# A four-layer graph network on one core: bias sums on VectorE, two element-wise steps by pieces of columns, and part of a table's zero fill held back

### What is the reference?

```python
h = relu(layernorm(x)); x = x + batch_norm(h + sparse_attention(h))       # layer 0
h = relu(layernorm(x)); x = x + sage2(relu(sage1(h)))                     # layer 1
#   sage(h) = mean_over_edges(h[src]) @ Wl.T + h @ Wr.T + b
h = relu(layernorm(x)); x = x + gelu(batch_norm(gcn(h) + b)) + h          # layer 2
h = relu(layernorm(x)); x = x + edge_attention(h, edge_attr) @ Wo + bo    # layer 3
#   edge_attention: softmax over the edges of a node, logits + edge_attr[e, head]
```

### What does the change do?

The sums of x and layer 1's second bias go from GpSimd to VectorE, behind the ten masks that it makes in `z1_vector`. Layer 0's batch norm is applied in three pieces of columns (417, 417, 416), on ScalarE and VectorE, and TensorE waits, block by block, only for the pieces that the block lies in. The Gelu and the residual of the last feature tile of layer 2 go by the same pieces, with the same waits in the turn that follows; the residual of an earlier tile is run one unit after the statistics of its tile rather than two units later still (behind the next tile's scale and shift). SyncE issues seven of the twelve fills as before, and the other five once all ten windows of counts are stored.

```diff
@@ -295,7 +295,7 @@
         h0 = vn
         FILLS = 96
         FILL = TABLE_ROWS * HEADS // 128 // FILLS
-        FILL_DMAS = 12
+        FILL_DMAS, FILLS_EARLY = 12, 7
         zeros = view(Mem.zeros, FILL)
 
         def load_x(queue, dest, part):
@@ -711,6 +711,8 @@
 
         def count_sync(sp):
             for j in range(FILL_DMAS):
+                if j == FILLS_EARLY:
+                    sp.wait_ge(s_cev, NB)
                 zero_table(sp, j)
 
         def count_gpsimd(pool):
@@ -1180,7 +1182,9 @@
             act.wait_ge(s_bn0, KT)
             nc.scalar.activation(sd[:, 0:KT], mv[:, 0:KT, 1], ACT.Sqrt, bias=epst[:, :]).then_inc(s_bn0r, 1)
             act.wait_ge(s_bn0s, 4)
-            nc.scalar.activation(aT[:, 0, :], aT[:, 0, :], ACT.Identity, bias=shift0[:, 0:1], scale=scale0[:, 0:1]).then_inc(s_bn0a, 1)
+            for c0, cn in CHUNKS:
+                piece = aT[:, 0, c0:c0 + cn]
+                nc.scalar.activation(piece, piece, ACT.Identity, bias=shift0[:, 0:1], scale=scale0[:, 0:1]).then_inc(s_bn0a, 1)
             act.wait_ge(s_most, 2)
             found = act.value_load(many[0:1, :], min_val=0, max_val=EDGES)
             with act.If(found < MANY):
@@ -1200,14 +1204,22 @@
             dve.wait_ge(s_bn0s, 3)
             nc.vector.tensor_tensor(shift0, bn0s[:, 1, :], nmr[:, 0:KT], ALU.subtract).then_inc(s_bn0s, 1)
             dve.wait_ge(s_bn0s, 4)
-            for m in range(1, KT):
-                nc.vector.tensor_scalar(aT[:, m, :], aT[:, m, :], scale0[:, m:m + 1], shift0[:, m:m + 1],
-                                        ALU.mult, ALU.add).then_inc(s_bn0d, 1)
-
-        def turned_block(source, banks=4, first=0):
+            for c0, cn in CHUNKS:
+                for m in range(1, KT):
+                    piece = aT[:, m, c0:c0 + cn]
+                    nc.vector.tensor_scalar(piece, piece, scale0[:, m:m + 1], shift0[:, m:m + 1],
+                                            ALU.mult, ALU.add).then_inc(s_bn0d, 1)
+
+        def columns_ready(i):
+
+            return next(n for n, (c0, cn) in enumerate(CHUNKS, 1) if (i + 1) * B <= c0 + cn)
+
+        def turned_block(source, banks=4, first=0, until=None):
 
             def produce_into(signal, emptied):
                 def produce(pe, i):
+                    if until and (i == 0 or columns_ready(i) > columns_ready(i - 1)):
+                        until(pe, columns_ready(i))
                     if i >= banks:
                         pe.wait_ge(emptied, i - banks + 1)
                     for k in range(KT):
@@ -1234,21 +1246,17 @@
         s_rc, s_b2add = sem("reciprocals"), sem("x_plus_b2")
         s_dt, s_dc = sem("dinv_turned"), sem("dinv_copied")
         s_x1p, s_x1 = sem("x1_part"), sem("x1")
+        def bn0_applied(pe, pieces):
+            pe.wait_ge(s_bn0a, pieces)
+            pe.wait_ge(s_bn0d, pieces * (KT - 1))
+
         ln1_v, ln1_s, ln1_pe, ln1_done, h1_turned = norm_and_turn(
             "ln1", xn, hn, add_bank(s_x1p, s_x1, xn, xld, reloaded=True, banks=2, first=4),
-            turned_block(aT, banks=2, first=4)(s_x1p, s_x1), turn_banks=(6, 2))
+            turned_block(aT, banks=2, first=4, until=bn0_applied)(s_x1p, s_x1), turn_banks=(6, 2))
         rest1 = [vn[:, i, :] for i in range(NB)]
         sp1 = split("h1", hn, rest1)
         g1 = gather("mean1", hn, rest1, sp1[2:], store_mean)
-        def sage1_gpsimd(pool):
-            pool.wait_ge(s_b2, 16)
-            pool.wait_ge(*h1_turned)
-            for i in range(NB):
-                nc.gpsimd.tensor_tensor(xn[:, i, :], xn[:, i, :], b2B, ALU.add).then_inc(s_b2add, 1)
-
         def sage1_tensor(pe):
-            pe.wait_ge(s_bn0a, 1)
-            pe.wait_ge(s_bn0d, KT - 1)
             ln1_pe(pe, beside=g1[4])
             pe.wait_ge(s_x1, NB)
             pe.wait_ge(*h1_turned)
@@ -1313,7 +1321,9 @@
                 if i >= 2:
                     dve.wait_ge(s_msaved[i % 2], 16 * (i // 2))
                 nc.vector.tensor_scalar(made_masks[i % 2], counts[:, i, :], 0.0, EMPTY, ALU.is_le, ALU.mult).then_inc(s_mmade, 1)
-
+            dve.wait_ge(s_b2, 16)
+            for i in range(NB):
+                nc.vector.tensor_tensor(xn[:, i, :], xn[:, i, :], b2B, ALU.add).then_inc(s_b2add, 1)
 
         def z1_tensor(pe):
             pe.wait_ge(s_wl[0], 16)
@@ -1438,13 +1448,16 @@
                 act.wait_ge(s_gag, m + 1)
                 nc.scalar.activation(sd[:, m:m + 1], mv[:, m, 1:2], ACT.Sqrt, bias=epst[:, :]).then_inc(s_grt, 1)
                 act.wait_ge(s_gin, 4 * m + 4)
-                nc.scalar.activation(aT[:, m, :], aT[:, m, :], ACT.Gelu, bias=shift2[:, m:m + 1],
-                                     scale=scale2[:, m:m + 1]).then_inc(s_gel, 1)
+                for c0, cn in CHUNKS if m == KT - 1 else ((0, N),):
+                    piece = aT[:, m, c0:c0 + cn]
+                    nc.scalar.activation(piece, piece, ACT.Gelu, bias=shift2[:, m:m + 1], scale=scale2[:, m:m + 1]).then_inc(s_gel, 1)
 
         def gcn_vector(dve):
             def residual(m):
-                dve.wait_ge(s_gel, m + 1)
-                nc.vector.tensor_tensor(aT[:, m, :], aT[:, m, :], hT[:, m, :], ALU.add).then_inc(s_res, 1)
+                for n, (c0, cn) in enumerate(CHUNKS if m == KT - 1 else ((0, N),)):
+                    piece = aT[:, m, c0:c0 + cn]
+                    dve.wait_ge(s_gel, m + n + 1)
+                    nc.vector.tensor_tensor(piece, piece, hT[:, m, c0:c0 + cn], ALU.add).then_inc(s_res, 1)
 
             g3_ready, g3_done = g3[2], g3[3]
             for u, (m, c0, cn) in enumerate(MC):
@@ -1468,8 +1481,8 @@
                     nc.vector.tensor_tensor(nmr[:, one], mv[:, m, 0:1], scale2[:, one], ALU.mult).then_inc(s_gin, 1)
                     dve.wait_ge(s_gin, 4 * m + 3)
                     nc.vector.tensor_tensor(shift2[:, one], par2s[:, 2, one], nmr[:, one], ALU.subtract).then_inc(s_gin, 1)
-                    if m >= 1:
-                        residual(m - 1)
+                elif u % 3 == 0 and m >= 1:
+                    residual(m - 1)
             residual(KT - 1)
 
 
@@ -1495,8 +1508,11 @@
         bo3B = view(Mem.cntB + D, D, p=B)
         s_b3, s_bo, s_xs, s_bq = sem("b3_loaded"), sem("x_plus_bo"), sem("x_saved_sem"), sem("negated_bq")
         s_x3p, s_x3 = sem("x3_part"), sem("x3")
+        def residual_added(pe, pieces):
+            pe.wait_ge(s_res, KT - 1 + pieces)
+
         ln3_v, ln3_s, ln3_pe, ln3_done, h3_turned = norm_and_turn(
-            "ln3", xn, hn, add_bank(s_x3p, s_x3, xn, xn, banks=2), turned_block(aT, banks=2)(s_x3p, s_x3), turn_banks=(2, 2))
+            "ln3", xn, hn, add_bank(s_x3p, s_x3, xn, xn, banks=2), turned_block(aT, banks=2, until=residual_added)(s_x3p, s_x3), turn_banks=(2, 2))
 
         def store_qk3(e, u, bank):
             m, c0, cn = MC[u % 12]
@@ -1534,7 +1550,6 @@
                 nc.gpsimd.tensor_tensor(xn[:, i, :], xn[:, i, :], bo3B, ALU.add).then_inc(s_bo, 1)
 
         def qkv3_tensor(pe):
-            pe.wait_ge(s_res, KT)
             pe.wait_ge(s_w3[2], 16)
             ln3_pe(pe, lambda pe, j: v3[0](pe, only=j))
             pe.wait_ge(s_w3[1], 16)
@@ -1844,7 +1859,6 @@
             def _(pool):
                 ln0_gpsimd(pool)
                 count_gpsimd(pool)
-                sage1_gpsimd(pool)
                 qkv3_gpsimd(pool)
                 attend3_gpsimd(pool)
 
```

### What does the profiler show before the change?

How to read it: one execution, slowest core, us unless ns; L and a number is a source line. 1 busy time by engine, 2 the same in 40 slices (tenths; PEclk the granted TensorE clock), 3 DMA queues, 4 the chain that set the end, 5 groups by cost and what they waited for, 6 DMA issues and landing times. The chain is left out here.

```text
span 1356.6 us, 19393 instructions
## 1 busy us (share of the span) xinstructions
PE 1259.3 (93%) x7776; PEld 724.0 (53%) x7776; DVE 838.6 (62%) x1374; ACT 626.6 (46%) x997; POOL 553.5 (41%) x246
## 2 busy tenths in 40 slices
PE   5999989999999699999957999969999999999998
PEld 3566763333333445555523444544556777777775
DVE  6897976899999691205002226363118888888885
ACT  5115878999998410010001111142016666666664
POOL 0000000588888788587881000003004444444443
PEclk9999999999999699999988999969999999999999
DMA  7579999411111411313110003071108777777750
GB/s 207 194 214 343 343 339 335 114 3 3 3 3 4 103 3 4 88 10 65 4 4 0 0 0 109 1 158 34 42 13 201 173 176 170 174 194 175 173 133 24
DMA packets 103928, 147.08 MB, mean 108 GB/s; under 512 B 72985, under 2 KB 73615, under 8 KB 101297
## 3 DMA queue, kind: packets, MB, share of 16 engines
q1 hardware_dynamic: 32911, 144.35, 37.8%
q0 software_dynamic: 70720, 1.06, 5.2%
q10 hardware_dynamic: 195, 0.27, 0.1%
HBM read 86.24 MB, written 59.05 MB: 107 GB/s over the span
## 5 line engine op out<-in xcount | busy, mean ns | idle before, releaser
L677 POOL DMA_INDIRECT edge_weights<-mem x170 | 375.8, 2210 | 325.7 <-issue 291.0
L415 PE MATMUL ps<-mem 128*128 128x417 f32 (+2 forms) x816 | 316.0, 543 | 4.5 <-DMA mem<-in_wk 3.4
L1632 POOL TENSOR_TENSOR mem<-mem 125x1250 f32<-125x1250 f32 x40 | 150.6, 3765 | 242.0 <-ACT mem L1724 242.0
L415 PEld LDWEIGHTS ps<-mem 128*128 128x128 f32 (+1 forms) x816 | 153.5, 191 | 143.2 <-issue 139.3
L492 PE MATMUL ps<-mem 125*128 125x417 bf16 (+1 forms) x1040 | 194.1, 348 | 4.0 <-DVE mem L1379 1.6
L1724 ACT ACTIVATE mem<-mem 125x1250 f32<-125x1250 f32 x80 | 108.3, 1353 | 113.2 <-DVE mem L1768 113.1
L492 PEld LDWEIGHTS ps<-mem 125*128 125x128 bf16 x1040 | 100.6, 97 | 97.7 <-issue 3.5
L1768 DVE CUSTOM_DVE_ANT_0 mem<-ps,mem 125x1251 f32<-125x1251 f32 x80 | 113.7, 1459 | 42.8 <-PE ps L1644 28.8
L1129 DVE SCALAR_TENSOR_TENSOR mem<-mem 125x834 f32<-125x834 f32 (+1 forms) x120 | 118.8, 1015 | 19.5 <-ACT mem L1040 18.7
L1048 ACT ACTIVATE mem<-ps,mem 125x834 f32<-125x834 f32 (+1 forms) x120 | 108.7, 964 | 9.9 <-PE ps L934 9.6
L1040 ACT ACTIVATE mem<-mem 125x834 f32<-125x834 f32 (+1 forms) x120 | 112.8, 1000 | 0.0
(11 more groups left out here) (165 smaller groups left out, 1414.0 us busy)
## 6 DMA issues: line engine op xcount, KB each, us to landing
edge_weights<-mem SPq DMA_DIRECT2D x12, 4072.0 KB, 42.8
mem<-edge_weights SPq DMA_DIRECT2D x10, 4375.0 KB
mem<-edge_keys_row SPq DMA_DIRECT2D x10, 1062.5 KB, 5.5
mem<-edge_weights SPq DMA_DIRECT2D x10, 507.8 KB
mem<-in_x SPq DMA_DIRECT2D x10, 448.0 KB
edge_masks<-mem SPq DMA_DIRECT2D x10, 305.2 KB
mem<-edge_masks SPq DMA_DIRECT2D x10, 273.4 KB
edge_weights<-mem POOLq DMA_INDIRECT x170
```

Of the source, the lines that this page charges most:

```text
L415: last = nc.tensor.matmul(bank(u)[:, 0:right.shape[-1]], left, right, start=(j == 0), stop=(j == len(pairs) - 1))
L677: pool.indirect_dma_start(table, bass.IndirectOffsetOnAxis(ap=widx[:, t:t + 1], axis=0), wsum[:, t, :], None, compute_op=ALU.add).then_inc ...
L1632: nc.gpsimd.tensor_tensor(p, p, weights[i % 2][:, :, 2 * pr + 1], ALU.mult).then_inc(s_wp, 1)
```

### How fast was the old version?

| what | value |
|---|---|
| median of three runs | 1361.08 us |
| profiled execution: its own time, span | 1358.38 us, 1356.6 us |
| TensorE matmul busy | 1259.3 us (93%) |
| VectorE, ScalarE, GpSimd busy | 838.6, 626.6, 553.5 us (62, 46, 41%) |
| table fills issued by SyncE (12 of 4072 KB) | from 87.45 us, over 129.27 us |
| DMA in 90 to 230 us | busy share 1.00 to 1.06, 318 to 358 GB/s |
| VectorE's last one-hot of the counting | starts at 197.53 us |
| ScalarE's last store of counts | 199.30 us, 1.43 us long |
| first and last start of a scatter DMA | 247.7 and 702.8 us |
| loads of the table for the last layer, first issue | 885.18 us |

### What happened to the run time?

Run time went down by 2.5%.

The kernel after takes 1325.88 us in the median of four runs (1324.96 to 1328.94), the kernel before 1360.21 us in four (1358.76 to 1361.65): the ratio is 0.9752, with a 95% interval of 0.9731 to 0.9772, so 34 us less. The profiled executions lie nearer to each other, 1358.38 and 1328.94 us, with spans of 1356.6 and 1327.2 us.

The account below looks back on a forecast made before the run. TensorE is busy in 93% of the span, so its standstills count. The terms 24 + 4.5 + 0.5 + 1.5 = 30.5 us gave a forecast of 1330.5 us, range 1324 to 1339 us.

Parts of the forecast that it names:

- The wait at layer 1's output: TensorE at layer 1's output, waiting for VectorE and GpSimd's bias sums: the whole wait of 22.4 us goes.
- the slow products behind it: First sixteen products after the pause at layer 1's output, 8.99 us against 7.03 us later: another 2 us gained.
- The ten sums on VectorE: Behind VectorE's masks, where it otherwise waits 37.8 us for TensorE: ten sums at about 0.7 us cost nothing.
- The wait behind the counting: TensorE's 6.55 us leaving the counting's branch: holding five fills frees the fetch and brings 4 to 5 us.
- The first seven fills: At 12 us each they end near 175 us, before the counting does near 200 us.
- late instructions: TensorE's nameless 6.55 us wait behind the counting taken as instructions fetched late behind the fills.
- The scatter: Held fills end near 265 us instead of 247, the scatter near 722 instead of 705, before the table's loads at 885 us.
- the forecast's way to a slower kernel: Late fills hold the scatter beyond 885 us, the last layer waits for its table: some 1370 us; slower, chance 0.02.
- Batch norm by pieces: Layer 0's batch norm on VectorE, with TensorE turning the first block beneath the pieces: 0.5 us gained.
- The nine pieces: Batch norm's 2.61 us on VectorE become some 3.5 us by nine smaller instructions.
- Gelu and residual by pieces: Gelu and residual, 1.43 and 1.46 us in a row, overlap: 1.5 us, part given back by an earlier tile's residual.

Follow-up runs that it names:

- the kernel with whole tiles: The kernel after with batch norm, the last Gelu and the residuals by whole tiles as before, bias sums on VectorE and five fills held: 1327.58 us.

### Why the prediction held, and where its steps were off

The main cause of the measured gain is the move of layer 1's bias sums from GpSimd to VectorE. On GpSimd they stood behind 170 scatter DMAs that nothing else needed yet, and VectorE waited 33.75 us and TensorE 22.37 us for them. With that move alone made in the kernel before, the kernel took 1333.06 us where the kernel before took 1368.98 us on the same chip, and TensorE no longer stood there. With the move alone undone in the kernel after, it took 1380.34 us on that chip and TensorE stood 46.74 us.

- The wait at layer 1's output was put at 22.4 us and the slow products behind it at 2 us. The traces give 24.5 us between the start of that output and the statistics two stages on. The ten sums on VectorE took 6.10 us, where VectorE had stood 37.8 us in the kernel before, as forecast.
- The wait behind the counting was forecast to give 4 to 5 us once the DMA engines were free at that moment. TensorE's wait fell by 3.5 us (6.55 to 3.09), VectorE's first mask came 3.7 us earlier net of an earlier start, and with the bias sums moved and neither step cut into pieces, holding the five fills took the kernel from 1333.06 to 1327.58 us, 5.5 us. So the size was about right, though in those two traces 1.2 us come from eight slow products behind a pause in layer 3, which took between 3.60 and 6.10 us in six traces. The first seven fills ended near 185 us and not 175, still ahead of the counting's end. The forecast took the wait for late instructions, while its rows name only "issue"; the traces bear it out. The wait is 6.4 to 7.1 us in three traces with fills running (DMA share 1.02 between 190 and 210 us in the kernel before) and 2.9 to 3.2 us in three without. In all six a 16 KB packet of an instruction queue lands inside the wait, and TensorE goes on 1.5 us after its end; the packet starts 3.8 to 4.6 us behind the counting's last product with fills running and 0.3 to 0.8 us without. That the packet is TensorE's is argued from these equal 1.5 us, and why it starts later is not shown. The Trainium skill's page "Runtime: NRT & Kernel Launch", section "Instruction fetch mechanics", says that a branch to a target outside the pages at hand forces a DMA fetch before the engine can go on. The traces agree with that: the wait stands where TensorE leaves the branch of the counting, and it ends behind such a packet each time.
- The scatter was to end near 722 us instead of 705 us. It did: its last DMA starts at 720.2 us and takes 2 us. That hit is partly luck. The scatter, which waits for the fills, began at 272.9 us and not near 265, and from its first start to its last it took 447.3 us where it took 455.1 in the kernel before. The table is first loaded at 855.48 us, so the forecast's way to a slower kernel was 133 us away.
- Batch norm by pieces was to bring 0.5 us. That step failed: it brought nothing, 5.63 us after against 5.59 before from the statistics to the first sum. The nine pieces were taken as 3.5 us and took 4.16, and the 1.55 us more on VectorE ate the 1.44 us that it had waited for TensorE.
- Gelu and residual by pieces were to bring 1.5 us net. They bring 1.5 us at the very end, but 0.5 us of that is lost before: the third tile's residual, now run between the last tile's first and second units, waits 0.40 us for its Gelu and holds up the last statistics. The net is 1.0 us: 12.72 us from the third tile's statistics to the first sum ahead of layer 3's norm in three traces with pieces, 13.71 to 13.72 us in three with whole tiles.
- The forecast of 1330.5 us lay 4.6 us above the median. Of this, 0.9 us is the base: it was taken as 1361.08 us, and the median of four runs is 1360.21. The terms do not explain the rest: they sum to about 29 us in the traces (24.5 + 3.7 + 0 + 1.0), and the profiled pair moved 29.4 us, while the medians moved 34.3 us. The profiled execution of after (1328.94 us) is the longest of its four, and that of before is 1.8 us below its median. The granted clock on record is 0.983 for the profiled execution of after and 0.984 to 0.985 for the other three, so less time at the lower clock is a candidate; those executions have no trace, and the cause stays open.

### What carries over to other kernels?

An engine that runs one long queue of slow work in order delays everything behind it, however small: look for a small operation that the critical path waits for and whose engine has just finished something unrelated, and move it to an engine that is idle before it is needed. Only then is the slow work free to be shifted for other reasons: holding the fills brought 5.5 us with the sums moved, and together with the pieces cost 11 us with the sums left behind the scatter. Cutting a step into pieces brings what the engine behind it waits, less what the smaller instructions cost; here 1.44 us against 1.55 us, nothing.

### What was not expected of the hardware?

The same kernel took 1360.21 us on one chip and 1368.98 us on another. The traces show one thing that can do this: with the same fills and the same scatter, the scatter began 9.4 us and ended 10.2 us later on the second chip (257.1 and 713.0 us against 247.7 and 702.8 us; a second trace there, also with all fills early, has 257.7 and 709.6 us), while TensorE came to layer 1's output at the same time (683.58 against 684.19 us). A kernel that waits for the scatter carries this into its time.

How long TensorE stays at its lower clock varies by more than the pieces bring. Ahead of layer 3, after standing 7.60 us and then turning blocks with pauses, its first eight projection products took 6.10 us in the kernel after. In the kernel with whole tiles, after 8.57 us and like pauses, they took 3.60 us. The windows of the two traces from the first turned blocks on (start and end, length, busy time and count of TensorE, its weight loads, VectorE, ScalarE and GpSimd, then the granted clock as a share of full speed, the DMA share and GB/s), first after, then whole tiles:

```profile
868.00:874.00 6.00, 3.79 (x17) 3.52 (x18) 5.72 (x20) 4.08 (x9) 0.00 (x0) 0.50 1.09 247
874.00:880.00 6.00, 6.00 (x11) 2.90 (x11) 0.00 (x0) 1.33 (x3) 0.00 (x0) 0.52 0.72 92
```

```profile
870.00:876.00 6.00, 3.88 (x19) 3.71 (x20) 5.54 (x19) 4.11 (x10) 0.00 (x0) 0.70 1.20 230
876.00:882.00 6.00, 6.00 (x23) 3.24 (x22) 1.77 (x6) 1.25 (x3) 0.00 (x0) 1.00 0.43 63
```

Granted 0.50 is the 1.2 GHz level and 1.00 the 2.4 GHz one. The clock rose ahead of the products in the second trace, and in the first only near their end; ahead of them TensorE was about as busy in both (3.79 and 3.88 of 6 us). Over the six traces those eight products took 6.10, 5.29 and 4.61 us with pieces and 5.21, 4.82 and 3.60 us with whole tiles, so that a single execution cannot show the pieces' 1.0 us in the total.
